# Cross-attention block on one core: written instruction orders for three engines, with the side work laid out anew

## What was changed

The units, `plan` and its costs go. Each quarter has a list of side steps (`BOTH`) and one string for each of three engines, whose letters are taken one after the other. For TensorE `s` is one score product, `m` a row maxima slot, `d` one product of side work, `p` a tile times V; for ScalarE `e` is an exponential, `r` a read of `side`, `c` the copy of the sum; for VectorE `m` is a row maximum, `i` the denominators, `n` the negation of the maxima, `x` and `b` moments, `a` and `y` sums into `resid`, `g` the silu. Side columns of a quarter (matmul passes counted) go from about 27, 30, 47 and 42 thousand to 35, 38, 39 and 33 thousand. `w2` becomes two steps for each half of the queries, of 128 queries each. A K or Q step and a `w1` step release `side` after the first reading, and the second result is made from SBUF: the first bf16 part by a copy, the tanh by one instruction in place of two. `neg_parts` is padded with zeros to 32 parts, so that `turn` is 128 rows wide; the DMA still takes 12 of them.

```diff
+FINISHING = ("wo", "h", "w1", "w2")
+BOTH = (
+    [("v", (1, 0)), ("v", (1, 1)), ("wo", 0), ("v", (1, 2)), ("v", (1, 3)), ("h", 0), ("wo", 1), ("w1", (0, 0)),
+     ("w1", (0, 1)), ("turn", 0), ("w1", (0, 2))],
+    [("ctx", (c, kc)) for c in range(2) for kc in range(KC)] + [("w1", (0, 3))]
+    + [("ctx", (c, kc)) for c in (2, 3) for kc in range(KC)] + [("k", (0, c)) for c in range(4)]
+    + [("x", 0), ("x", 1), ("q", 0), ("turn", 0), ("w2", (0, 0))],
+    [("w2", (0, 1)), ("v", (0, 0)), ("h", 1), ("v", (0, 1)), ("w1", (1, 0)), ("v", (0, 2)), ("w1", (1, 1)),
+     ("v", (0, 3)), ("k", (1, 0)), ("turn", 0), ("k", (1, 1))],
+    [("k", (1, 2)), ("k", (1, 3)), ("w1", (1, 2)), ("q", 1), ("w1", (1, 3)), ("w2", (1, 0)), ("w2", (1, 1)),
+     ("turn", 0)],
 )
...
+TENSOR = (
+    "pmddsssmmsddddddmssmpmdsssdmdsmddsdddmmpssmmsddmdmdssspmmsddddmddssddmpmmdssssmdmpmmssssmddddmpmsmds"
+    "mdmssddmsmppmsmdssmdmssmdmdmssmsspdmmssdddmssssmddddmppmmddsssmsdmdmpmm",
...
+SCALAR = (
+    "ceereeereeeereereereeeeeereeerreeeer",
...
+VECTOR = (
+    "mmmimimmmmmmmmmmabmmbbmmmmmmmmmmmmmmammbmmmmmmmmnmmgmbmmbgmmmmmmmg",
...
-    first, second = {"turn": (QT, 1), "x": (QT, 1), "k": (1, KC), "q": (1, KC), "wo": (2, 2), "h": (KC, 2), "w1": (2, KC), "w2": (2, FM)}[kind]
+    first, second = {"turn": (QT, 1), "x": (QT, 1), "k": (1, KC), "q": (1, KC), "wo": (2, 2), "h": (KC, 2), "w1": (2, KC), "w2": (1, FM)}[kind]
...
-        neg_parts = sb("neg_parts", [P, QT, PARTS, 4], BF16)
+        neg_parts = sb("neg_parts", [P, QT, P // 4, 4], BF16)
...
-                    nc.scalar.activation(whole[:, n % 2, 0:w], src[:, 0:w], ACT.Identity, bias=bias, scale=scale)
-                    last = nc.scalar.activation(parts[:, 0, off:off + w], src[:, 0:w], ACT.Identity, bias=bias,
-                                                scale=scale)
+                    nc.scalar.activation(whole[:, n % 2, 0:w], src[:, 0:w], ACT.Identity, bias=bias, scale=scale)\
+                        .then_inc(side_read, 1)
+
+                    act.wait_ge(side_read, step_value(start, k))
+                    nc.scalar.copy(parts[:, 0, off:off + w], whole[:, n % 2, 0:w]).then_inc(first_parts, 1)
+                    return
                 else:
                     hf, m2 = arg
+                    for half in range(2):
+                        m = 2 * m2 + half
+                        last = nc.scalar.activation(ffT[:, m, :], src[:, QH * half:QH * (half + 1)], ACT.Identity,
+                                                    bias=half_b1[:, m:m + 1], scale=0.5)
+                    last.then_inc(side_read, 1)
+
+                    act.wait_ge(side_read, step_value(start, k))
                     if m2 > 0:
 
                         act.wait_ge(silu_done, b * 8 + (4 * hf + m2))
-                    last = halves_step(src, kind, arg, ffT, tanh_sb, hT)
+                    nc.scalar.activation(tanh_sb[:, :], ffT[:, 2 * m2:2 * m2 + 2, :].rearrange("p m q -> p (m q)"),
+                                         ACT.Tanh).then_inc(tanh_made, 1)
+                    return
...
+                for what in VECTOR[q]:
+                    if what == "m":
+                        for slot in slots_at(b, q, next(row)):
+                            if maxima(b, q, slot):
+                                read_rows(*maxima(b, q, slot))
...
+                for what in TENSOR[q]:
+                    if what == "s":
+                        make_scores(b, q, *divmod(next(score), 2))
+                    elif what == "m":
+                        for slot in slots_at(b, q, next(row)):
+                            if maxima(b, q, slot):
+                                make_rows(*maxima(b, q, slot))
+                    elif what == "d":
+                        todo = next(side)
+                        if todo:
+                            k, kind, which, product, n, last = todo
+                            s, c = half_of(kind, which)
+                            b_of = per_quarter(1, bm, qm, 1) if kind == "turn" else batch_of(b, kind, which)
+                            side_product(b_of, s, start, k, kind, c, product, n, last)
+                    else:
+                        t = next(tile)
+                        if t >= 0:
+                            multiply_v(b, q, t)
...
-                    ins = nc.tensor.matmul(side[0:4 * PARTS, P * i:P * (i + 1)],
+                    ins = nc.tensor.matmul(side[:, P * i:P * (i + 1)],
...
-                    ins = nc.tensor.matmul(side[:, D * i:D * (i + 1)], ffT_of[hf][:, j, P * i:P * (i + 1)], w2_sb[:, j, :],
+                    t = arg[1]
+                    ins = nc.tensor.matmul(side[:, 0:D], ffT_of[hf][:, j, P * t:P * (t + 1)], w2_sb[:, j, :],
                                            start=(j == 0), stop=(j == FM - 1))
```

More of the change, by code:

```diff
@@ L23 @@
+import itertools
 from contextlib import ExitStack
@@ new lines, with kept @@
+SCALAR = (
+    "ceereeereeeereereereeeeeereeerreeeer",
+    "ecrereereereerreererreeerereerererereerreeee",
+    "ceeeeeeerererereeereeeeereereerereere",
+    "eceerreereeereeeereeeeeeeeeeereee",
+)
+VECTOR = (
+    "mmmimimmmmmmmmmmabmmbbmmmmmmmmmmmmmmammbmmmmmmmmnmmgmbmmbgmmmmmmmg",
+    "mmmmmmimmmmxmmxmmimmxmmmmmmmmmmmmmmmmmmmmmmmmgnmmmmmmmmmmmmy",
+    "mmmmmmmimymmmmmmmmimmmmmmmmmmmmmmmmmmmmgmmmmnmmmmmmmmmmgmm",
+    "mmmmmmmmmmmmmimmmmmimmmmmmgmmgmmmmmmmmymmmmmmnmmmymmmmmmmmm",
+)
+def kept(q, keep):
+    return [step for step in BOTH[q] if keep(step[0])]
@@ L104 @@
+FIRST = tuple(kept(q, lambda kind: kind not in FINISHING) for q in range(4))
+LAST_BATCH = (BOTH[0],) + tuple(kept(q, lambda kind: kind in FINISHING + ("turn",)) for q in (1, 2)) \
+    + (kept(3, lambda kind: kind in FINISHING),)
 PER_BATCH = sum(map(len, BOTH))
@@ L127, in starts, with half_of, batch_of @@
     return [first + sum(map(len, quarters[:q])) for q in range(4)]
[L130 to L136, removed]
+def half_of(kind, arg):
+    return arg if kind in ("k", "v") else (arg, 0) if kind == "q" else (None, arg)
+def batch_of(b, kind, arg):
+    return b - 1 if kind in FINISHING else b if kind == "v" and arg[0] == 1 else b + 1
 def products(kind, arg):
@@ L143, in products, with side_products, chosen @@
         return [(t, kc) for t in tiles_in(c) for kc in (range(KC) if kind == "v" else [arg[1]])]
-    first, second = {"turn": (QT, 1), "x": (QT, 1), "k": (1, KC), "q": (1, KC), "wo": (2, 2), "h": (KC, 2), "w1": (2, KC), "w2": (2, FM)}[kind]
+    first, second = {"turn": (QT, 1), "x": (QT, 1), "k": (1, KC), "q": (1, KC), "wo": (2, 2), "h": (KC, 2), "w1": (2, KC), "w2": (1, FM)}[kind]
     return [(i, j) for i in range(first) for j in range(second)]
-def products_at(steps, u):
+def side_products(q, steps):
     found = []
[L151 to L155, removed]
-    return found
+    for step in BOTH[q]:
+        todo = products(step[0], half_of(*step)[1])
+        for n, product in enumerate(todo):
+            found.append((steps.index(step),) + step + (product, n, n == len(todo) - 1) if step in steps else None)
+    return found
+def chosen(q, steps, kinds):
+    return [(steps.index(step),) + step if step in steps else None for step in BOTH[q] if step[0] in kinds]
 M_ROWS = QT * 4
@@ L184, in maxima @@
     return b + (q + ahead) // 4, (q + ahead) % 4, m
[L188 to L212, removed]
 def wait(eng, sem, value):
@@ L534, in quarter @@
                 last = isinstance(b, int) and b == B - 1
-                kinds = [step[2:] for step in steps]
+                kinds = steps
                 if q == 0:
@@ L643, in scale_group, with splits @@
                         .then_inc(att_ready, 1)
-            def splits(b, s, start, steps):
-                for k, (_, _, kind, arg) in enumerate(steps):
+            def splits(b, steps):
+                for kind, arg in steps:
                     if kind in ("k", "q"):
-                        read_parts(b, s, start, k, arg if kind == "k" else NCH)
+                        s, c = half_of(kind, arg)
+                        read_parts(b, s, c if kind == "k" else NCH)
             def prologue():
@@ L663, in prologue @@
                     pool.wait_ge(stack_ones, s + 1)
[L664 removed]
+                for s, kind, arg in PROLOGUE:
                     if s == 1:
[L666 removed]
+                        read_parts(0, s, arg if kind == "k" else NCH)
                 pool.wait_ge(bo_made, 1)
@@ L671, in quarter @@
             def quarter(b, q, start, steps):
-                kinds = [step[2:] for step in steps]
-                ahead, s = PREPARED[q]
+                kinds = steps
                 if q == 3:
-                    splits(b + ahead, s, start, steps)
+                    splits(b + 1, steps)
                 if q > 0:
@@ L781, in copy_group, with exponentials @@
                 nc.scalar.copy(o_sb[:, :], o_ps[:, :]).then_inc(o_copied, 1)
+            def exponentials(b, q, u):
+                t, pair = u // 2, u % 2
+                rows = keys_in(t)
```

(111 more changed lines are left out.)

72 lines of the change are left out of this document (32 added, 40 removed).

## The program it belongs to

```python
qn = _layer_norm(Q, ln_q_g, ln_q_b)
q = (qn @ Wq + bq).reshape(B, Lq, H, DH).transpose(0, 2, 1, 3)
k = (KV @ Wk + bk).reshape(B, Lkv, H, DH).transpose(0, 2, 1, 3)
v = (KV @ Wv + bv).reshape(B, Lkv, H, DH).transpose(0, 2, 1, 3)
scores = jnp.einsum('bhqd,bhkd->bhqk', q, k) / jnp.sqrt(jnp.float32(DH))
attn = jax.nn.softmax(scores, axis=-1)
ctx = jnp.einsum('bhqk,bhkd->bhqd', attn, v)
ctx = ctx.transpose(0, 2, 1, 3).reshape(B, Lq, D)
x = Q + (ctx @ Wo + bo)
h = _layer_norm(x, ln_ff_g, ln_ff_b)
ff = jax.nn.silu(h @ W1 + b1) @ W2 + b2
return x + ff
```

## Where the time went without the edit

| | |
|---|---|
| time, median of 3 (lowest to highest) | 3663.59 us (3660.82 to 3664.49) |
| profiled execution: time, span | 3659.6 us, 3657.8 us |
| granted TensorE clock, mean | 0.992 |
| busy: TensorE matmul (PE), VectorE (DVE), ScalarE (ACT), GpSimd (POOL) | 96%, 68%, 61%, 26% |
| chain that ended last, by engine | PE 81%, DVE 12%, ACT 3%, issue 2%, DMA 1% |
| chain, by line | `o_ps` 20%, `rows_ps` 19%, scores 14%, `chunk_max` 8% |
| VectorE row maxima, L974 | 3328 of 666 ns, 2117.2 us |
| ScalarE exponentials, L821 | 1664 of 1024 ns, 1676.9 us |

### One profiled run, no edit

The page is one execution under the profiler, slowest core; times in us unless marked ns, Lnnn a source line. Parts: engine busy times, 40 slices in busy tenths (PEclk is TensorE's granted clock), DMA queues, the critical chain, the costliest instruction groups (busy, mean ns, idle before and its releaser), DMA issues.

```text
span 3657.8 us, 52477 instructions
## 1 busy us (share of the span) xinstructions
PE 3495.7 (96%) x19620; PEld 1552.4 (42%) x19620; DVE 2474.9 (68%) x4580; ACT 2243.8 (61%) x2979; POOL 950.3 (26%) x1340
## 2 busy tenths in 40 slices
PE   6899999999999999999999999999999999999997
PEld 2333444444444444443444444444444444434434
DVE  6767667676676767667676676766767676676761
ACT  2566666666666665666656666566666656666564
POOL 5122223121231322323222241212313223132202
PEclk8999999999999999999999999999999999999999
DMA  4223212132221222212232121321213222122200
GB/s 97 60 40 63 40 33 46 34 66 42 36 49 32 59 42 52 41 30 52 42 66 40 29 48 35 66 43 33 50 32 61 43 44 49 30 53 42 43 7 12
DMA packets 121535, 162.96 MB, mean 45 GB/s; under 512 B 37040, under 2 KB 102592, under 8 KB 118208
## 3 DMA queue, kind: packets, MB, share of 16 engines
q1 hardware_dynamic: 120896, 159.40, 22.2%
q10 hardware_dynamic: 384, 0.20, 0.0%
HBM read 46.43 MB, written 8.39 MB: 15 GB/s over the span
## 4 chain that ended last, share of the span: by engine, by line
PE 81%; DVE 12%; ACT 3%; issue 2%; DMA 1%; SPq 0%; POOL 0%; ACTq 0%; DVEq 0%
PE o_ps L1197 20%; PE rows_ps L1163 19%; PE scores L1178 14%; DVE chunk_max L974 8%; PE side L1131 6%; PE side L1128 6%; PE side L1117 5%; PE side L1109 5%; ACT probs L821 2%; PE side L1113 1%; PE side L1121 1%; DVE stats L852 1%; DVE resid L879 1%; PE side L1100 1%; ACT ctxT L738 1%
## 5 line engine op out<-in xcount | busy, mean ns | idle before, releaser
L974 DVE TENSOR_REDUCE chunk_max<-rows_ps 128x1 f32<-128x512 f32 (+1 forms) x3328 | 2117.2, 666 | 1049.8 <-PE rows_ps L1163 1041.5
L821 ACT ACTIVATE probs<-scores 128x1024 f32<-128x1024 f32 (+1 forms) x1664 | 1676.9, 1024 | 1135.3 <-PE scores L1178 1128.3
L1163 PE MATMUL rows_ps<-k_stack,q_stack 96*128 96x512 bf16 (+1 forms) x4096 | 1215.7, 338 | 83.9 <-DVE chunk_max L974 52.4
L1178 PE MATMUL scores<-q_stack,k_stack 99*128 99x512 bf16 (+1 forms) x3328 | 1036.5, 379 | 7.2 <-DMA q_stack<-shift_parts 4.2
L1197 PE MATMUL o_ps<-probs,v_sb 128*32 128x512 f32 x6656 | 886.3, 605 | 0.4 <-ACT probs L821 0.4
L1163 PEld LDWEIGHTS rows_ps<-k_stack,q_stack 96*128 96x128 bf16 x4096 | 332.0, 97 | 1169.9 <-DVE chunk_max L974 960.9
L1178 PEld LDWEIGHTS scores<-q_stack,k_stack 99*128 99x128 bf16 (+1 forms) x3328 | 324.8, 100 | 303.7 <-issue 42.0
L585 POOL TENSOR_TENSOR rest<-whole,k_parts 128x512 f32<-128x512 f32 x124 | 117.1, 944 | 962.8 <-ACT k_parts L766 928.3
L1128 PE MATMUL side<-hT,w_sb 128*128 128x256 f32 x968 | 258.6, 379 | 0.0
L1197 PEld LDWEIGHTS o_ps<-probs,v_sb 128*32 128x32 f32 x6656 | 130.8, 108 | 294.3 <-issue 220.4
L1131 PE MATMUL side<-w_sb,ffT 128*128 128x256 f32 x960 | 244.9, 381 | 0.6
(11 more groups left out here) (126 smaller groups left out, 2054.0 us busy)
## 6 DMA issues: line engine op xcount, KB each, us to landing
k_stack<-k_parts SPq DMA_DIRECT2D x768, 50.0 KB, 2.2
k_stack<-k_stack SPq DMA_DIRECT2D x192, 200.1 KB, 5.6
ctx_nat<-in_ctx SPq DMA_DIRECT2D x47, 512.0 KB, 4.0
q_stack<-q_stack SPq DMA_DIRECT2D x192, 64.0 KB, 3.4
q_stack<-q_parts SPq DMA_DIRECT2D x756, 16.0 KB, 1.8
x_nat<-in_x SPq DMA_DIRECT2D x16, 512.0 KB, 6.1
resid<-in_x SPq DMA_DIRECT2D x32, 256.0 KB, 2.7
out<-resid SPq DMA_DIRECT2D x32, 256.0 KB, 2.5
```

The costliest lines, as they stand in the source:

```text
L821: nc.scalar.activation(probs[0:rows, (q + t) % 2, 2 * LQ * pair:2 * LQ * (pair + 1)], scores[0:rows, 2 * LQ * pair:2 * LQ * (pair + 1)], A ...
L974: nc.vector.tensor_reduce(dst, src, AX.X, ALU.max).then_inc(rows_read, 1)
L1163: last = nc.tensor.matmul(rows_ps[:, m % 2, d0:d0 + w], q_stack[s][0:STACK, h, P * t:P * (t + 1)], k_stack[s][0:STACK, h, k0:k0 + w], star ...
L1178: ins = nc.tensor.matmul(scores[0:keys_in(t), LQ * j:LQ * (j + 1)], k_stack[s][:, h, P * t:P * t + keys_in(t)], q_stack[s][:, h, :], start ...
```

## Measured

Change in run time: -6.1%.

| | before | after |
|---|---|---|
| time, median | 3663.83 us (3660.82 to 3664.49, 4 runs) | 3438.85 us (3437.97 to 3439.85, 4 runs) |
| ratio, 95% interval | | 0.9386 (0.9373 to 0.9398) |
| span of the profiled execution | 3657.8 us | 3437.1 us |

What follows compares the result with a forecast made beforehand. TensorE was taken to bound the kernel, except in bare tiles, where VectorE's maxima do. A batch of 222.3 us could fall to 209 us; half of that 13 us, 16 times 6.5 us, gave 3555 us, range 3450 to 3670 us.

Steps and rivals of the forecast that it cites:

- the wait at stake: Row products' weight loads on TensorE: they waited 59.1 us for VectorE in one batch, part of it covered by running matmuls.
- Bare tiles are bound by VectorE, and dense ones by TensorE: Tiles without side work take 3.05 to 3.31 us through VectorE's maxima, against TensorE's 2.84 us; 0.2 to 0.5 us lost each.
- the even spread of side work: New lists give each quarter 33 to 39 thousand side columns, strings spread them over the tiles; few tiles stay bare.
- Half of the bound: Of at most 13 us per batch, half was expected, as VectorE's other work still interrupts its maxima: 16 times 6.5 us.
- The bound of 209 us per batch: 52 tiles of 2.84 us, 148 us, plus about 61 us of side work; 13 us less per batch, or 3450 us.
- The full-width turn costs nothing: The turn made full width streams the same columns, so it was said to cost nothing.
- The earlier release of the side bank: Releasing the side bank earlier was said to help where side steps follow closely; no size given.
- Two more steps and sums of the second MLP matrix: Two more steps and sums for each batch, said to add a few tenths of a microsecond each.
- The way to the slower side: Strings tie three engines together, full banks meet: each of 52 tiles waits 0.07 us more, 60 us in all, 3720 us; slower 0.20.

## Afterwards

### Why the prediction was wrong about the size, and where

The prediction said faster, 3555 us, with 3450 us at the low end; 3438.85 us came. The direction was right, and so was the wait at stake, TensorE's for VectorE at the row maxima. The gain was 225 us where 109 us were expected, and it was put down to the wrong part of the change.

**The main cause.** TensorE and VectorE waited for each other at the row maxima, and the written strings order TensorE's row products and VectorE's maxima so that they fit each other. With all work and all other orders kept, and only TensorE's row products put back at even shares of the columns, so that no other product passes more than three of them, the kernel took 3559.2 us: 119 of the 225 us were gone (about 4 of them, by estimate, as the move also parts two products with V that stood together), and VectorE was at 10% of the chain instead of 2%. The kernel before points the same way: with its orders kept and its maxima made cheaper by leaving half the columns out, 423 instead of 666 ns, it gained 121 us.

**Bare tiles are bound by VectorE, and dense ones by TensorE.** The prediction read this from tiles without side work, which took 3.05 to 3.31 us where TensorE's own work is 2.84 us. At 3.31 us the chain does go through a maximum (0.70 us). At 3.05 us it does not; that tile holds a turn, and TensorE alone makes it longer:

```profile
1125.32 0.22 PE rows_ps L1163
1125.54 0.32 PE side L1103 x4
1125.86 0.32 PE scores L1178
```

So the lower end of the 0.2 to 0.5 us per bare tile was no wait for VectorE. Nor is spreading the side work over the tiles enough. With the new lists of side steps, and the orders of all three engines made by the rule of the kernel before (maxima at even shares of a tile, products with V at its end), the kernel took 3835.9 us, 4.5% more than before: side steps waited for the reading of their one bank, besides the waits for the maxima. The prediction gave the gain to the even spread of side work, by lists and strings, so that few tiles stay bare. But 119 us went although that spread was kept. Whether lists as even as these are needed for such an order was not tried.

**Half of the bound, because VectorE's sums, moments and negation still interrupt its maxima.** This is the step that failed most: 6.5 us per batch were expected, and 15.0 us came (222.3 to 207.3 us). The interruptions are all still there (VectorE is busy 2505 us, before 2475 us), and they cost TensorE little: VectorE holds 2% of the chain, and its maxima alone are 2%; before, its sums and moments had 1% each beside the maxima. The likely reason, which no run tests apart, is that an interruption of 0.4 to 0.7 us only costs TensorE time if a row product stands there that needs the bank; a string can put scores, side products or a product with V in its place. There was no row behind the size of the discount.

**The bound of 209 us per batch.** It was taken as a floor, and 207.3 us were measured, with about 3 us of waits still in them (an estimate). It charged each tile with the 2.84 us of a dense one. In these are about 0.24 us for going into and out of the products with V, which two groups in a row share: the 11 such pairs of a batch save 2.7 us. With another product put between the two groups of each pair the kernel took 36 us more (3478.9 us), and its batch 209.9 us. The bound also charged 52 full tiles, though the row products of the last 65 keys in each quarter have fewer columns, some 1.7 us less per batch (an estimate from column counts). With both terms the bound would be near 204.6 us. The Trainium skill, page "TensorEngine Tiling (Array Packing)", section Key Properties, says that changing the tiling mode drains TensorE. The trace agrees: 0.24 us for each stay at the 32-column products, whether it holds one group or two.

**The full-width turn costs nothing.** It streams the same columns, as the prediction said, and it brings something, which the prediction left out: with the turn 12 columns wide again the kernel took 3451.3 us, about 8 us more, and the trace has 0.2 us more at each, in the turn and the product behind it.

**The earlier release of the side bank.** It was named as a help and not sized. With the bank released only after both results were made from it, as in the kernel before, the kernel took 3463.5 us, 21 us more.

**Two more steps and sums of the second MLP matrix.** A few tenths of a microsecond per batch on VectorE. The prediction counted these. Half-size sums take 416 ns and full ones 691 ns, so two halves cost 0.14 us more than a full one, 0.3 us per batch. It was not tried apart.

**The way to the slower side.** The strings were said to be able to make full banks meet, 60 us in all. Orders can cost this much, as 3835.9 us with other strings show. With these strings the shares of VectorE and ScalarE in the chain fell (12% to 2%, 3% to 1%).

The single steps sum to 119 + 36 + 21 + 8 = 184 of the 225 us. They need not add up, since a wait can hide another. What remains, about 40 us, may lie in the even lists, in where the side products stand and in the strings of VectorE and ScalarE; no run separates these.

### What to carry to other kernels

When several engines hand small pieces to each other through two banks, count the waits of the engine that bounds the kernel, and take them, and not a fraction without a row behind it, as the most that an order of instructions can win; here about 11.5 of 14.4 us per batch went (estimates). Ask of an interruption on the other engine whether the bounding engine has something else that it can do there. Look for the fixed cost of changing the kind of product, by comparing one group with two in a row, before calling a dense stretch a floor. Don't count on spreading work evenly by itself: with even lists and orders that didn't fit them, this kernel was 4.5% slower than before. TensorE waited there for the one bank that the steps share; the likely cure, not tried apart, is room between the last product of one step and the first of the next.

### What the runs showed of the hardware

Going from products with 128-column weights to those of 32 columns and back costs 0.24 us, once for each stay there, however many groups it holds: 1.86 us for two groups together, 2.10 us for two apart. Products with 12-column weights pay too: 0.2 us for each turn of four such products and what stands behind it, against a turn padded with zeros to 128 columns, though both stream the same. Changing between float32 and bf16 products with full-width weights costs nothing that the chain shows. In the kernel after, float32 products of the MLP (0.87 us for four) and bf16 row products (0.22 us) follow each other without a gap:

```profile
1014.08 0.22 PE rows_ps L1207
1014.30 0.87 PE side L1175 x4
1015.16 0.22 PE rows_ps L1207
```

A page that calls TensorE 96% busy can hide much. Before, the busy share was 96%, and about 14.4 of 222 us per batch were waits (an estimate); after, it is 98% at a time 6% shorter. The share of the chain (81%, then 95%) told it better. The Trainium skill, page "Perfetto Trace Analysis", section "Per-instruction lifecycle: what the profiler-reported window actually captures", says that TensorE's end times in a profile are estimated from the size of an instruction and the delay of SBUF. The traces agree in that row products of 512 columns have a mean of 386 ns before and 385 ns after, while the chain gives 0.22 us to each where they follow each other closely.
